# Attention and feed-forward on eight cores: loads and tiles reordered, second-block Q spread over eleven attention pairs, 44 feed-forward groups moved among the attention pairs

**Trace summary.** How to read it: one execution, slowest core, us unless ns; L and a number is a source line. 1 busy time by engine, 2 the same in 40 slices (tenths; PEclk the granted TensorE clock), 3 DMA queues, 4 the chain that set the end, 5 groups by cost and what they waited for, 6 DMA issues and landing times.

```text
span 2259.6 us, 30021 instructions; the slowest of 8 cores (2253.5 to 2259.6 us)
## 1 busy us (share of the span) xinstructions
PE 2094.5 (93%) x9688; PEld 858.2 (38%) x9688; DVE 799.0 (35%) x1339; ACT 781.6 (35%) x1274; POOL 495.4 (22%) x637
## 2 busy tenths in 40 slices
PE   0998999999878888699999999999999999999999
PEld 0543332222212222244444444444444444444444
DVE  3643455765485444226222222222222222222222
ACT  1433898788999999010000010000010000010000
POOL 0000123445522555411111111111111111111111
PEclk9999999999989999799999999999999999999999
DMA  8433111113000000244444444446544444444446
GB/s 179 153 94 94 19 20 19 26 23 103 1 1 1 1 1 1 79 146 149 154 154 150 156 151 149 158 149 201 172 159 152 156 149 155 153 150 156 151 151 194
DMA packets 70803, 250.27 MB, mean 111 GB/s; under 512 B 8192, under 2 KB 8448, under 8 KB 68480
## 3 DMA queue, kind: packets, MB, share of 16 engines
q0 software_dynamic: 58608, 214.59, 31.3%
q1 hardware_dynamic: 12048, 33.76, 4.4%
HBM read 152.51 MB, written 8.39 MB: 71 GB/s over the span
## 4 chain that ended last, share of the span: by engine, by line
PE 79%; ACT 8%; issue 5%; DVE 4%; DMA 2%; POOL 1%; ACTq 0%; SPq 0%; DVEq 0%; POOLq 0%
PE pf L290 65%; ACT et L644 7%; PE pav L319 5%; PE ps L308 4%; PE ps L248 2%; PE ps L238 2%; DMA ring<-x 2%; PE pav L226 1%; DVE qm L446 1%; DVE q L438 1%; ACT sigma L648 0%; DVE rm L450 0%; DVE bst L378 0%; DVE den L504 0%; DVE bias_s L417 0%
## 5 line engine op out<-in xcount | busy, mean ns | idle before, releaser
L290 PE MATMUL pf<-q,ring 128*128 128x512 bf16 x4096 | 888.3, 380 | 23.1 <-DMA ring<-wf 22.4
L644 ACT ACTIVATE et<-ps,bias_s 128x512 bf16<-128x512 f32 x1024 | 619.5, 756 | 55.7 <-PE ps L310 52.7
L290 PEld LDWEIGHTS pf<-q,ring 128*128 128x128 bf16 x4096 | 401.1, 98 | 509.0 <-issue 27.9
L660 ACT ACTIVATE et<-pf,sg_s 128x512 f32<-128x512 f32 x128 | 88.0, 687 | 1198.5 <-PE pf L290 1198.5
L681 POOL DMA_DIRECT2D ring<-wf x384 | 203.1, 529 | 1107.9 <-PE pf L290 1090.4
L290 PE MATMUL pf<-fused,ring 128*128 128x512 bf16 x2048 | 443.3, 379 | 0.0
L319 PE MATMUL pav<-et,v_tm 128*128 128x512 bf16 x1024 | 307.3, 392 | 6.6 <-DVE fused L496 5.5
L290 PEld LDWEIGHTS pf<-fused,ring 128*128 128x128 bf16 x2048 | 200.4, 98 | 241.6
L308 PE MATMUL ps<-q,k_fm 64*128 64x512 bf16 x512 | 200.9, 392 | 63.8 <-ACT et L644 63.1
L472 DVE SCALAR_TENSOR_TENSOR sqb<-et,pf 128x512 bf16<-128x512 f32 x128 | 87.9, 687 | 466.8 <-ACT et L660 466.8
L310 PE MATMUL ps<-q,k_fm 64*128 64x512 bf16 x512 | 203.9, 398 | 0.0
(11 more groups left out here) (93 smaller groups left out, 1059.5 us busy)
## 6 DMA issues: line engine op xcount, KB each, us to landing
ring<-wf POOLq DMA_DIRECT2D x384, 512.0 KB, 3.5
ring<-x SPq DMA_DIRECT2D x11, 1024.0 KB, 4.8
ring<-wqt POOLq DMA_DIRECT2D x16, 512.0 KB, 5.1
q<-x SPq DMA_DIRECT2D x5, 1024.0 KB, 5.1
x1a<-xt SPq DMA_DIRECT2D x1, 4096.0 KB, 18.9
x1b<-xt SPq DMA_DIRECT2D x1, 4096.0 KB, 19.1
yt<-x1a SPq DMA_DIRECT2D x16, 256.0 KB, 4.5
yt<-x1b SPq DMA_DIRECT2D x16, 256.0 KB, 4.3
```

Source lines behind the costliest of these rows:

```text
L290: ins = t.matmul(bank, w, rhs, start=(c == 0), stop=(c == n - 1))
L644: a.activation(et[:, (2 * n + s) % 10, :], sbank[2 * (n % 2) + s][:], AF.Exp, bias=bias_s[:, 2 * P + s:2 * P + s + 1], scale=0.125).then_i ...
L660: a.activation(th, fbank[GI[key] % 2][:], AF.Tanh, scale=sg_s[:, 16 * qt + it:16 * qt + it + 1]).then_inc(S["th"], 1)
```

**Old kernel.**

| | before |
|---|---|
| time, median of 3 | 2263.66 us (2261.55 to 2470.05) |
| profiled execution, time | 2261.43 us |
| profiled execution, span | 2259.6 us |
| TensorE matmul busy | 2094.5 us (93%) |
| VectorE busy | 799.0 us (35%) |
| ScalarE busy | 781.6 us (35%) |
| GpSimd busy | 495.4 us (22%) |

**Reference program.**

```python
x = x + attn(layernorm(x));  x = x + ffn(layernorm(x))
# attn: q = x @ Wq.T; k = x @ Wk.T; v = x @ Wv.T
#   a_dot = softmax(q k^T / 8) v        (4 query heads share one key head)
#   a_mem = elu(q) @ memory / (elu(q) @ memory_norm)
#   out   = a_dot * (1 - w) + a_mem * w,   w = sigmoid(memory_weight)
# ffn: (silu(x @ w_gate * s_gate) * (x @ w_up * s_up)) @ w_down * s_down
```

**Patch.**

1. Prologue: the first token tile is loaded ahead of the constants, the V weights come in four loads with a semaphore each, the other loads wait for earlier ones; K of a token quarter is projected one tile later; only one Q group (of four) stays in the prologue.
2. The second block's Q groups move from pairs 0 to 13 into pairs 3 to 20 (`Q1_AT`); the first block's stay, one a pair.
3. Four feed-forward groups of the first query block run in each of the pairs 21 to 31 (44 in all), and there the steps go in twos: two steps' scores, then their V matmuls, then the filler of both.
4. GpSimd issues the loads of those pairs between its sums; the last pair's sum and the last moments are likewise mixed with loads. `avs` lies in `q1` from pair 21 on, and `th` has a tile of its own.

```diff
+LN2_STEPS = {18: (9, 11, 13, 15), 19: (2, 8, 9, 11, 13, 15), 20: (2, 8, 9, 11, 13, 15)}
+Q1_AT = {3: (0,), 5: (1,), 8: (2,), 11: (3,), 14: (4, 5), 15: (6,), 16: (7, 8), 17: (9, 10), 18: (11,), 19: (12, 13),
+         20: (14, 15)}
+F_FROM = 21
+N_EARLY = 4 * (32 - F_FROM)
 def pair_groups(P):
-    if b == 0 and j < 16:
-        return ([("qn", j - 1, 1)] + md + [("q", j, 0)] + mf[0:2] + [("q", j, 1)] + mf[2:4] + [("qn", j, 0)])
...
+    if P >= F_FROM:
+        at = 4 * (P - F_FROM)
+        f = ffn_groups(0)[at:at + 4]
+        return norms + md + f[0:1] + mf[0:2] + f[1:3] + mf[2:4] + f[3:4]
...
+    big = [("q", P + 2, 0)] if P < 14 else []
...
+    big += [("q", j, 1) for j in js]
...
-POST = [("q", 0, 0), ("kn", 10), ("q", 0, 1), ("kn", 11), ("kn", 12), ("qn", 0, 0), ("q", 1, 0), ("kn", 13),
-        ("kn", 14), ("kn", 15), ("q", 1, 1), ("qn", 0, 1), ("qn", 1, 0)]
+POST = [("k", 3, 0), ("k", 3, 1), ("k", 3, 2), ("q", 0, 0), ("kn", 12), ("kn", 13), ("k", 3, 3), ("kn", 14), ("qn", 0, 0)]
...
+REST = FFN[0][N_EARLY:]
+FFN_ORDER = REST[:V_LS] + [("ls", 1, 0), ("ls", 1, 1)] + REST[V_LS:] + FFN[1]
...
 # TensorE
             for P in range(32):
                 for k in range(16):
...
+                    elif k % 2 == 0:
+                        scores(P, k)
+                        scores(P, k + 1)
+                        for Pa, kt in AV_AT.get(16 * P + k, []) + AV_AT.get(16 * P + k + 1, []):
+                            attend(Pa, kt)
+                        for key, c in FILL[P][k] + FILL[P][k + 1]:
+                            part(key, c)
...
 # ScalarE, in the loop over pairs
+                    for key in DONE[n]:
+                        if key[0] == "g":
+                            gate_tanh(key)
...
 # GpSimd
-            g.dma_start(out=wv[:].rearrange("p c f -> p (c f)"), in_=wvt_d[:], single_packet=True
-                        ).then_inc(S["wv"], 16)
+            for c in range(4):
+                g.dma_start(out=wv[:, 4 * c:4 * c + 4, :].rearrange("p c f -> p (c f)"),
+                            in_=wvt_d[:, c * 2048:(c + 1) * 2048], single_packet=True).then_inc(S["wv%d" % c], 16)
+            g.wait_ge(S["wv3"], 16)
             for kc in range(4):
...
+                g.wait_ge(S["apply"], kc + 1)
...
+            for P in range(F_FROM - 1, 32):
+                m, st = MEM_AT.get(P), STAT_AT.get(P)
+                load(at)
+                pair_sum(P - 1)
+                if m:
+                    mem_sum(m, range(0, 2))
+                load(at + 1)
+                if st:
+                    moments(st, range(0, 1))
+                load(at + 2)
...
+                load(at + 3)
...
-            for unit in range(20, 400):
+            load(at)
+            load(at + 1)
+            pair_sum(31)
+            g.wait_ge(S["padd"], 32)
+            for c in range(4):
+                load(at + 2 + c)
+                moment(1, 12 + c)
+            for unit in range(at + 6, N_UNITS):
                 load(unit)
-                if unit == 21:
-                    pair_sum(31)
-                    moments((1, 3))
 # SyncE
             for i in range(16):
+                if i == 1:
+                    y.dma_start(out=mw_s[:], in_=mw_d[:]).then_inc(S["mw"], 16)
+                    y.dma_start(out=eyeb[:], in_=eyeb_d[:]).then_inc(S["eye"], 16)
+                    y.wait_ge(S["wv1"], 16)
+                if i == 2:
+                    y.wait_ge(S["wv3"], 16)
```

More of the change, by code:

```diff
@@ L25 @@
 SEM_NAMES = (
-    "const", "wv", "wk", "memw", "xs0", "xs1", "xs2", "x1a", "x1b", "out",
+    "eye", "mw", "const", "wv0", "wv1", "wv2", "wv3", "wk0", "wk1", "wk2", "wk3", "memw", "xs0", "xs1", "xs2", "x1a", "x1b", "x1c", "out",
     "ring0", "ring1", "ring2", "ring3",
@@ L37 @@
 LS_AT = 17
-LN2_AT = (18, 19, 20)
+LN2_STEPS = {18: (9, 11, 13, 15), 19: (2, 8, 9, 11, 13, 15), 20: (2, 8, 9, 11, 13, 15)}
+LN2_AT = {16 * P + k: c for c, (P, k) in enumerate((P, k) for P, ks in LN2_STEPS.items() for k in ks)}
+Q1_AT = {3: (0,), 5: (1,), 8: (2,), 11: (3,), 14: (4, 5), 15: (6,), 16: (7, 8), 17: (9, 10), 18: (11,), 19: (12, 13),
+         20: (14, 15)}
+F_FROM = 21
+N_EARLY = 4 * (32 - F_FROM)
 V_LS = 24
@@ L53, in pair_groups @@
     mf = [("mf",) + m + (fc,) for fc in range(4)] if m else []
-    if b == 0 and j < 16:
-        return ([("qn", j - 1, 1)] + md + [("q", j, 0)] + mf[0:2] + [("q", j, 1)] + mf[2:4] + [("qn", j, 0)])
[L56 to L60, removed]
+    ls = [("ls", 0, 0), ("ls", 0, 1)] if P == LS_AT else []
+    before = Q1_AT.get(P - 1, ())
+    norms = [("qn", P + 1, 0)] if 1 <= P <= 14 else [("kn", 15)] if P == 0 else []
+    norms += [("qn", j, 1) for j in before[-1:]]
+    if P >= F_FROM:
+        at = 4 * (P - F_FROM)
+        f = ffn_groups(0)[at:at + 4]
+        return norms + md + f[0:1] + mf[0:2] + f[1:3] + mf[2:4] + f[3:4]
+    js = Q1_AT.get(P, ())
+    small = [("qn", js[0], 1)] if len(js) == 2 else []
+    big = [("q", P + 2, 0)] if P < 14 else []
+    if P == 0:
+        big = [("q", 1, 0)] + big
+        small = [("qn", 1, 0)]
+    big += [("q", j, 1) for j in js]
+    if len(big) == 1:
+        return norms + md + big + mf + ls
+    return norms + md + big[:1] + mf[0:2] + big[1:] + small + mf[2:4] + ls
 def ffn_groups(b):
@@ L108 @@
     KV.append(("v", _i))
-    if _i % 4 == 3:
-        KV += [("k", _i // 4, kc) for kc in range(4)]
+    if _i % 4 == 0 and _i > 0:
+        KV += [("k", _i // 4 - 1, kc) for kc in range(4)]
+KV += [g for g in POST if g[0] in ("k", "q")]
 KVI = {g: i for i, g in enumerate(KV)}
-def unit_of(key):
-    return key[1] if key[0] == "q" else 16 + FV[key]
+UNIT = {}
+FREED_BY = []
+for _g in Q_FIRST + ORDER:
+    if _g[0] in ("q", "g", "u", "d"):
+        UNIT[_g] = len(FREED_BY)
+        FREED_BY.append(_g)
+FIRST_OF = {UNIT[g]: g for g in reversed(list(UNIT))}
+PAIR_UNITS = [[UNIT[g] for g in p if g in UNIT] for p in PAIRS]
+N_UNITS = len(FREED_BY)
 def slot_of(unit):
     return (unit + 2) % 4
-def freed_by(unit):
-    return ("q", unit, 1) if unit < 16 else (FFN[0] + FFN[1])[unit - 16]
 def build_nc():
@@ L208, in build_nc, with avs_of @@
         lnst = [et[:, 4 * s:4 * s + 4, :].rearrange("p a t -> p (a t)") for s in range(2)]
-        th = et[:, 8:10, :].rearrange("p a t -> p (a t)").bitcast(F32)
         ga = sqb[:, 0, :]
-        avs = [fused[:, 12 + 2 * s:14 + 2 * s, :].rearrange("p a t -> p (a t)").bitcast(F32) for s in range(2)]
+        avs_f = [fused[:, 12 + 2 * s:14 + 2 * s, :].rearrange("p a t -> p (a t)").bitcast(F32) for s in range(2)]
+        avs_q = [q1[:, 2 * s:2 + 2 * s, :].rearrange("p a t -> p (a t)").bitcast(F32) for s in range(2)]
+        def avs_of(P):
+            return avs_f if P < F_FROM else avs_q
         sig32 = sigma[:].rearrange("p a t -> p (a t)").bitcast(F32)
@@ L237, in project_v @@
                 for c in range(16):
+                    if i == 0 and c % 4 == 0:
+                        t.wait_ge(S["wv%d" % (c // 4)], 16)
                     ins = t.matmul(sbank[gi % 4][:], lnq[i // 4][:, c, (i % 4) * 128:(i % 4 + 1) * 128],
@@ L243, in project_k @@
                 gi = KVI["k", qt, kc]
-                if qt == 0 and kc == 0:
-                    t.wait_ge(S["wk"], 64)
+                if qt == 0:
+                    t.wait_ge(S["wk%d" % kc], 16)
                 t.wait_ge(S["kvfree"], gi - 3)
@@ L248, in project_k, with project_q @@
                     ins = t.matmul(sbank[gi % 4][:], wk[:, kc, c * 128:(c + 1) * 128], lnq[qt][:, c, :],
+                                   start=(c == 0), stop=(c == 15))
+                ins.then_inc(S["kv"], 1)
+            def project_q(key):
+                gi = KVI[key]
+                unit = UNIT[key]
+                t.wait_ge(S["ring%d" % slot_of(unit)], 16)
+                t.wait_ge(S["kvfree"], gi - 3)
+                for c in range(16):
+                    ins = t.matmul(sbank[gi % 4][:], ringw[slot_of(unit)][:, c, :], lnq[0][:, c, :],
                                    start=(c == 0), stop=(c == 15))
@@ L301, in scores @@
                 q = qs[P // 16]
-                if k == 0:
+                if n == 0:
+                    t.wait_ge(S["kvfree"], len(KV))
+                if k == 0 and P >= 1:
                     t.wait_ge(S["ffree"], GI["q", P % 16, P // 16] + 1)
-                if n == 0:
-                    t.wait_ge(S["kvfree"], 32)
                 if n >= 2:
@@ L320, in attend @@
                              start=(kt == 0), stop=(kt == 15)).then_inc(S["av"], 1)
-            t.wait_ge(S["const"], 16 * 7)
-            t.wait_ge(S["memw"], 32)
+            t.wait_ge(S["eye"], 16)
             transposes(0)
-            for i in range(16):
+            project_v(0)
+            transposes(1)
+            for i in range(1, 16):
                 if i < 15:
@@ L328, in run_pe @@
                 project_v(i)
-                if i >= 6:
-                    group(("kn", i - 6))
-                if i % 4 == 3:
+                for m in KN_AT.get(i, ()):
```

(158 more changed lines are left out.)

73 lines of the change are left out of this document (41 added, 32 removed).

**Predicted.** TensorE projections bound the start, ScalarE exponentials the attention pairs (early ones slower with two Q groups), TensorE the feed-forward; -29, -33, -153 with +83, and -20 sum to -152 from 2263.66, about 2112; predicted 2114 us, range 2080 to 2160.

**After the run.** Change in run time: -4.8%.

The change makes the kernel faster: the ratio of the times is 0.9518, 95% interval 0.9491 to 0.9546, which is about 2154 us (2153.12 and 2154.99) against 2263. Runs in which the cores of one die ran at a lower clock, two of the four of the changed kernel among them, are left out of every time given here.

What follows compares the result with a forecast made beforehand.

Steps and rivals of the forecast that it cites:

- The prologue was to give 29 us: Before the first score matmul: three Q groups and waits leaving, perhaps 17 us, better-ordered first loads about 12 more: -29.
- The spread of Q: Pairs 0 to 20: they lose most of the difference between 22.9 and 19.5 us, except pairs keeping two groups: -33.
- Each of the eleven pairs was to be bound by TensorE at about 27 us: Pairs 21 to 31: four groups add 13.9 us of TensorE to each, about 27 us instead of 20: +83.
- 44 groups leave the end at 3.47 us each: Feed-forward part behind the pairs: 44 groups fewer there, at 3.47 us each: -153.
- Most of the 22.4 us stall goes: Weight-load stall at the feed-forward start: loads issued between GpSimd's vector work remove most of it: -20.
- The way to the other side: Eleven pairs: loads behind softmax-sum work stall each 22.4 us, 246 us in all, about 2358 us; slower by over 2% 0.03.

**Why the prediction was right, and where its terms were off.**

The main cause of the gain is that 44 feed-forward groups moved from a stage in which TensorE sets the pace into eleven attention pairs in which ScalarE set it. With all groups put back behind the pairs, and the rest of the change kept, the kernel took 2203.2 us, against about 2154 with them in the pairs: 49 of the 109 us. A moved group costs 3.42 us at the end (150.7 us for 44) and only 2.31 us in a pair (101.5 us), because a pair without them lasts 19.6 us for ScalarE's 32 exponentials while TensorE has gaps. The other parts make up the rest: the stall behind the last pair (24 us off the part behind the pairs at the same number of groups), the shorter prologue (20.7 us on the slowest core, 24.7 on the median core), and the pairs with Q (12 us).

The prediction had the sign, the mechanism of the main cause and the range right, but the time lies near the upper end of the range. Four of the five terms below were too favourable, and it is the width of the range, 80 us, that took them in. Point by point:

- *The prologue was to give 29 us, 17 from the Q groups that leave it and 12 from the order of the first loads.* It gave 20.7 on the slowest core. The order alone, put back, costs 8 us on the median core and 5 on the slowest. That leaves about 16 us for the Q groups and the waits between the small groups, near the 17; this part was not undone alone. TensorE did start 33 us earlier, but then waited for token tiles: 14.90, 5.61 and 5.47 us are the longest of these waits. With the old order TensorE started 22 us later and began with K only 4.65 us later. The step that failed is to take an earlier start for an earlier end while the loads, not TensorE, set the pace.
- *The spread of Q was to give 33 us in pairs 0 to 20: the early pairs lose their second group, and the late ones have room for it.* This is the term that was most off: the stretch fell by 12.2 us. The first half came true: pairs 0 to 13 fell by 32.6 us (334.7 to 302.2). The step that failed is the second: pairs 14 to 20, which took over twelve Q groups, rose by 20.3 us (140.4 to 160.7), and the sum had put that at nothing. With ten of the twelve taken out again they took 146.0 us. A Q group in a late pair is cheap, some 1.5 to 1.7 us, but not free. The pairs also hold three groups more in all than before, those that left the prologue; the sum took them off there and added them nowhere. Spreading is still better than crowding: with one of these groups in each of the pairs 0 to 15 the kernel took 31 us longer.
- *Each of the eleven pairs was to be bound by TensorE at about 27 us, +83 us in all.* The mechanism was right: TensorE waited for 10.5 us in 317. The size was not: +101.5 us. Six plain pairs took 26.4 to 27.4 us, as forecast. Three with the memory groups took 31.3, the last, also with memory groups, 29.0, and the first 33.5, where TensorE waited 2.6 us for the normalized input of the feed-forward and ScalarE 5.1 us for the scores behind it. On average a pair took 28.8 us and had taken 19.6: the price of a plain pair was put on all eleven, although the memory groups of four of them (20 matmuls, 4.3 us at 0.216 us) were in the code.
- *44 groups leave the end at 3.47 us each, -153 us.* With all of them put back the part behind the pairs was 150.7 us longer.
- *Most of the 22.4 us stall goes, -20 us.* All of it went, and 24 us with it, since the matmuls behind the stall had also run slowly. With the loads put back behind the last sums a stall of 11.69 us returned, and the time rose by about 13 us. The other half is put down to something the prediction did not name: the last reciprocals in one go, so that GpSimd waits for them 1.53 us instead of 12.18; no run tried this alone.
- *The way to the other side, a stall of 22.4 us in each of the eleven pairs,* did not come about: no wait for a weight load stands among TensorE's waits there. GpSimd issues a pair's four loads one by one while the pair before runs.

The five differences, 8 + 21 + 18.5 + 2.3 - 4, are the 46 us by which the forecast sum of -152 missed the -106 us of the span.

The steps in twos are 12 of the 49 us: with the steps one by one the eleven pairs took 12.3 us longer. The gate's tanh comes in between the exponentials on ScalarE; no table load stands among ScalarE's rows of pairs 21 to 31. The Trainium skill, "ScalarE: Activation LUTs", section "Table sets: the hidden batching unit", says that exp and tanh share one set; the trace agrees, with 16 tanh and 352 exponentials there and no load.

**What to carry to other kernels.**

Work that is bound by one engine is best moved into a stage that another engine bounds, and its price there is the amount by which that stage grows, not zero: here 2.31 us a group against 3.42. When a sum takes work off one stage, write down the stage that receives it, and price each pair or step with all that it holds, not the plain one. A queue that both loads and computes should issue its loads between its sums, and what its sums wait for is part of the load's latency.

**What the runs showed of the hardware.**

- A change between the score matmuls, which use 64 of 128 rows at a time, and the full-height ones costs TensorE time: a pair of scores was followed by another pair after 0.22 us (755.96 to 756.18) and by a full-height matmul after 0.32 us (756.18 to 756.50). The Trainium skill, "TensorEngine Tiling (Array Packing)", section "Key Properties", says that a change of tiling mode drains the engine; the trace agrees in that the change costs time, 0.1 us here, and cannot show the draining itself. With 88 more rounds of such changes, eleven pairs took 12.3 us longer.
- A wait of TensorE can cost more than its own length, through the clock. While TensorE sat idle for 22.38 us behind the last pair of the kernel before, the granted clock fell to 0.50 (1.2 and not 2.4 GHz) and stayed there for 4.3 us of the work behind. The 60 matmuls behind the stall took 15.22 us, where 60 make 13.1 us at the pace just before it (17.43 us for 80). That is why 24 us went with a stall of 22.4.
- The early start pays for its waits in the same way. Sixteen V matmuls behind the waits of 5.61 and 5.47 us took 5.34 and 5.00 us, against 3.62 us later; the clock was at 0.50 from 41.79 to 48.62 and from 62.27 to 69.10 us. Behind the wait of 14.90 us they took 5.14 us as well; the clock's records of this core begin only at 35 us, so no row shows it there. The old order of the loads pays about as much, 5.58 and 5.15 us behind waits of 4.31 and 6.44 us, so the clock does not explain why the early start gave so little. Windows of all engines, the kernel before and then the changed one (stretch, us, busy and count of PE, PEld, DVE, ACT and POOL, granted clock, DMA share, GB/s):

```profile
925.54:949.43 23.89, 4.30 (x11) 1.58 (x12) 0.00 (x0) 0.00 (x0) 16.92 (x17) 0.50 0.25 88
```

```profile
41.79:48.62 6.83, 5.13 (x25) 2.97 (x26) 4.92 (x9) 2.03 (x3) 0.53 (x1) 0.50 0.96 240
```

- With the tiles and weights loaded one behind the other, the eight cores reach the first exponential 11 us apart (178.7 to 189.8; 6 to 10 us apart in the four other runs with this order that were profiled); with the order of before, 3 us apart. The slowest core gains 5 us where the median core gains 8.
